# Which engine weights the experts' activation and which makes the low part of the gated rows

## The diff under test

VectorE now multiplies the activation by the token weights, right ahead of its product with the up part, and no longer makes the low part. GpSimd makes the low part of every unit, shared ones too, and no longer weights. Two waits are new: the product of unit k waits for the low part of unit k-3, since it overwrites the tile that GpSimd reads, and VectorE waits for the loaded weight rows.

```diff
@@ -1593,14 +1593,12 @@
             for b in range(2):
                 high_part(pool, b)
                 low_part(pool, b)
-            for k in range(UNITS):
+            for k in range(UNITS + 1):
                 b, n = divmod(k, NU)
-                if n < E:
-                    if n == 0:
-                        pool.wait_ge(s_cb[b % 2], 16 * (b // 2 + 1))
-                    pool.wait_ge(s_es, k + 1)
-                    g = eg[:, k % RING, :].rearrange("p (i t) -> p i t", t=P)
-                    pool.tensor_tensor(g, g, rows_of(1 - b % 2, n, n + 1), ALU.mult).then_inc(s_eu, 1)
+                if k:
+                    pool.wait_ge(s_eh, k)
+                    pool.tensor_tensor(epp[:, (k - 1) % RING, 1, :], ep[:, (k - 1) % RING, :],
+                                       epp[:, (k - 1) % RING, 0, :], ALU.subtract).then_inc(s_el, 1)
                 post_pool(pool, NBK + k)
                 if n == 5 and 0 < b < NB - 1:
                     pool.wait_ge(s_eg, NU * b)
@@ -1719,15 +1717,16 @@
                 post_freed(dve, NBK + k)
                 if b:
                     tail(b - 1, n)
-                if 1 <= k <= UNITS:
-                    dve.wait_ge(s_eh, k)
-                    dve.tensor_tensor(epp[:, (k - 1) % RING, 1, :], ep[:, (k - 1) % RING, :],
-                                      epp[:, (k - 1) % RING, 0, :], ALU.subtract).then_inc(s_el, 1)
                 if b < NB:
+                    dve.wait_ge(s_es, k + 1)
+                    if n == 0:
+                        dve.wait_ge(s_cb[b % 2], 16 * (b // 2 + 1))
                     if n < E:
+                        g = eg[:, k % RING, :].rearrange("p (i t) -> p i t", t=P)
+                        dve.tensor_tensor(g, g, rows_of(1 - b % 2, n, n + 1), ALU.mult).then_inc(s_eu, 1)
                         dve.wait_ge(s_eu, E * b + n + 1)
-                    else:
-                        dve.wait_ge(s_es, k + 1)
+                    if k >= RING:
+                        dve.wait_ge(s_el, k - RING + 1)
                     dve.tensor_tensor(ep[:, k % RING, :], up_bank[k % RING][:, :], eg[:, k % RING, :],
                                       ALU.mult).then_inc(s_ep, 1)
                 post_dve(dve, NBK + k)
```

## The program it belongs to

```python
combine = jnp.zeros((t, E), xt.dtype).at[jnp.arange(t)[:, None], topi].set(topv)
g = _silu(jnp.einsum('td,edh->eth', xt, exp_w1))
u = jnp.einsum('td,edh->eth', xt, exp_w3)
yexp = jnp.einsum('eth,ehd->etd', g * u, exp_w2)
routed = jnp.einsum('te,etd->td', combine, yexp)
shared = _silu(xt @ sh_w1) * (xt @ sh_w3) @ sh_w2
return (routed + shared).reshape(b, s, d)
```

## The kernel as it stood

| | before |
|---|---|
| median time | 1143.3 us |
| the profiled execution | 1145.97 us, its span 1144.2 us |
| mean granted TensorE clock | 0.971 |
| PE busy | 1046.1 us (91%) |
| DVE busy | 893.0 us (78%) |
| ACT busy | 674.2 us (59%) |
| POOL busy | 508.9 us (44%) |
| chain that ended last | PE 66%, DVE 22%, ACT 5%, issue 5% |

### Its profile

How to read it: one execution, slowest core, us unless ns; L and a number is a source line. 1 busy time by engine, 2 the same in 40 slices (tenths; PEclk the granted TensorE clock), 3 DMA queues, 4 the chain that set the end, 5 groups by cost and what they waited for, 6 DMA issues and landing times.

```text
span 1144.2 us, 26739 instructions
## 1 busy us (share of the span) xinstructions
PE 1046.1 (91%) x9288; PEld 768.4 (67%) x9288; DVE 893.0 (78%) x2042; ACT 674.2 (59%) x1645; POOL 508.9 (44%) x466
## 2 busy tenths in 40 slices
PE   3868699999999999999998988889998999899997
PEld 3545567777777776677765766657765677677774
DVE  4588779889877778887788777897779877877764
ACT  2454355555555666667665756757674766565563
POOL 2036423313333455522212237768876554466452
PEclk9788789999999999999999999999999999999999
DMA  9982323323333334322222144133333052213320
GB/s 298 372 359 79 106 80 120 122 72 111 111 107 102 110 117 121 110 76 73 71 64 61 55 116 129 47 97 103 103 101 99 13 159 83 83 52 117 95 81 19
DMA packets 83587, 125.76 MB, mean 110 GB/s; under 512 B 9089, under 2 KB 65921, under 8 KB 79361
## 3 DMA queue, kind: packets, MB, share of 16 engines
q1 hardware_dynamic: 73216, 98.86, 28.4%
q0 software_dynamic: 10240, 25.18, 6.9%
HBM read 71.32 MB, written 52.69 MB: 108 GB/s over the span
## 4 chain that ended last, share of the span: by engine, by line
PE 66%; DVE 22%; ACT 5%; issue 5%; DMA 0%; SPq 0%; POOL 0%; DVEq 0%; ACTq 0%; POOLq 0%
PE bank L1375 9%; PE wide L1400 8%; PE bank L1445 7%; PE bank L1648 6%; PE bank L1638 6%; PE wide L1638 6%; PE bank L1428 4%; DVE epp L1724 3%; PE bank L1437 3%; PE bank L975 3%; PE bank L1362 2%; DVE kvw L1731 2%; PE bank L968 1%; PE bank L1389 1%; PE bank L1382 1%
## 5 line engine op out<-in xcount | busy, mean ns | idle before, releaser
L1603 POOL TENSOR_TENSOR kvw<-kvw,hq 128x512 f32<-128x512 f32 x128 | 172.0, 1344 | 155.9 <-ACT kvw L1691 154.5
L1487 DVE SCALAR_TENSOR_TENSOR att<-reach,endrel,wide 128x1024 f32<-128x1024 f32 x160 | 204.8, 1280 | 42.7 <-PE wide L1400 38.9
L252 POOL DMA_INDIRECT routed_rows<-hq,idxs x128 | 129.3, 1010 | 194.1 <-DVE att L1487 146.9
L899 POOL DMA_INDIRECT gst<-attended_rows,idxs x128 | 134.0, 1047 | 176.9 <-DVE att L1487 75.8
L1724 DVE TENSOR_TENSOR epp<-kvw,epp 128x512 fp32r<-128x512 f32 x160 | 137.2, 857 | 88.0 <-ACT epp L1699 85.8
L1648 PE MATMUL bank<-epp,w2p 128*128 128x512 f32 x480 | 163.4, 449 | 11.3 <-DVE epp L1724 11.2
L1375 PE MATMUL bank<-kvw,turned 128*128 x320 | 141.6, 525 | 8.8 <-ACT turned L1284 5.2
L1699 ACT ACTIVATE epp<-kvw 128x512 fp32r<-128x512 f32 x160 | 100.5, 628 | 82.1 <-DVE kvw L1731 80.2
L1638 PE MATMUL bank<-hp,w1p 128*128 128x512 f32 x480 | 138.9, 398 | 0.0
L1638 PE MATMUL wide<-hp,w3p 128*128 128x512 f32 x480 | 138.6, 397 | 0.0
L1691 ACT ACTIVATE kvw<-bank 128x512 f32<-128x512 f32 x160 | 94.7, 592 | 67.0 <-PE wide L1638 66.5
(11 more groups left out here) (265 smaller groups left out, 1890.2 us busy)
## 6 DMA issues: line engine op xcount, KB each, us to landing
hq<-weight_rows SPq DMA_DIRECT2D x16, 2048.0 KB, 10.0
routed_rows<-zero SPq DMA_DIRECT2D x4, 5120.0 KB, 24.2
rows<-routed_rows SPq DMA_DIRECT2D x80, 256.0 KB, 2.8
attended_rows<-ob SPq DMA_DIRECT2D x80, 128.0 KB
out<-fin SPq DMA_DIRECT2D x16, 256.0 KB, 2.3
routed_rows<-hq,idxs POOLq DMA_INDIRECT x128, 2.4
gst<-attended_rows,idxs POOLq DMA_INDIRECT x128
hq<-in_ew SPq DMA_DIRECT2D x3, 512.0 KB, 6.6
```

The costliest lines, as they stand in the source:

```text
L252: pool.indirect_dma_start(hs[s], bass.IndirectOffsetOnAxis(idxs[:, t, k:k + 1], 0), hq[:, t, :], None, bounds_check=BLOCKS[s] * P - 1, oob ...
L899: pool.indirect_dma_start(gst[:, u, k, :], None, orow[s], bass.IndirectOffsetOnAxis(idxs[:, t, k % TOPA:k % TOPA + 1], 0), bounds_check=BL ...
L1487: dve.scalar_tensor_tensor(out=att[:, n % 2, :, :], in0=reach[:, :, :].rearrange("p a c -> p (a c)").unsqueeze(1) .to_broadcast([P, 4, 2 * ...
L1603: pool.tensor_tensor(g, g, rows_of(1 - b % 2, n, n + 1), ALU.mult).then_inc(s_eu, 1)
```

## On the chip

Slower: a run takes 0.86% more time than it did.

The changed kernel takes 1155.2 us (median of 11 runs, 1152.7 to 1160.8) beside 1145.2 us for the kernel before in 11 runs (1141.4 to 1150.1). The ratio is 1.0086, with a 95% interval of 1.0059 to 1.0114: slower by some 10 us. Run again later, beside the last experiments, it had a ratio of 1.0083 (1.0050 to 1.0116).

A forecast was written before the change was run, and what follows sets the result against it. TensorE bounds the experts' stage from about 1000 us; from 700 to 1000 us VectorE is part of what holds it up. Of some 24 us idle TensorE about 10 come back: 1143.3 - 10 = 1133 us, range 1121 to 1147.

The forecast's parts named there:

- Only the mixed half can change: Experts' stage: only 700 to 1000 us can shorten, with some 24 us of idle TensorE; from about 1000 us TensorE is full.
- VectorE's wait for ScalarE's high part goes away: VectorE, experts' stage: its low part's waits, 85.8 us in all, give way to a wait for the silu, long done.
- "That stays": VectorE and GpSimd operations on SBUF alone shut each other out (VectorE's took 1.79 us); unchanged, as the weighting is such again.
- The 28 us of low parts saved on VectorE: VectorE, experts' stage: 32 shared units cost it nothing in place of 32 low parts of 0.86 us, 28 us.
- The rival: Late GpSimd low parts delay TensorE's down product, 1 us for some 10 batches: 1153 us; chance of slower (over 0.3%) 0.20.

## Afterwards

### Why the prediction was wrong

It forecast 1133 us, 10 less than before, within 1121 to 1147; the kernel took 1155 us, 10 more. The main cause is that VectorE is held up by GpSimd's `tensor_tensor` for longer than before, in the stretch where VectorE sets the pace: 49 us above its undisturbed time in the first five of the 16 batches, where it was 22, while the stage lost 10.1 us there. Part of these 10.1 us, 4.6 by estimate, is TensorE at a lower granted clock, which followed waits for VectorE.

- **Only the mixed half can change (the first nine batches, with later batches' work between the units), and VectorE holds it up there: right.** The first five batches of the experts' stage grew by 10.1 us, the next four by 1.1, and what comes after them, where TensorE is full, stayed within 0.1 us.
- **VectorE's wait for ScalarE's high part goes away: right, but too large a gain for it.** From 690 to 1000 us VectorE waited 48.2 us for the high part before; after, it waits 20.3 us for the silu ahead of the weighting, which I had called long done. When GpSimd's part of a unit was replaced by fills of nearly the same length that read nothing, in each kernel, the stage took 443.1 us in the old order and 441.1 us in the new one, with ratios of 0.9822 and 0.9786 to the kernel before. So the new order is worth 2 us by the traces and about 4 by the ratios (intervals overlap), not 10. Both of these kernels leave the part out that GpSimd computed, so this is the worth of the order and not of a finished kernel.
- **"That stays", on the two engines shutting each other out: this is the step that failed.** I had a row in which VectorE's 0.69 us took 1.79, and put the change in this cost at nothing because the weighting is again an operation on SBUF alone. The cost depends on when the two meet. GpSimd's operation used to begin with the silu; the change starts it 0.7 us or more after VectorE's product, over the weighting and the small operations that follow. In the first five batches nearly the same number of VectorE instructions is held under it (40 before, 41 after), but GpSimd has 0.96 us left on average when they begin, in place of 0.58. VectorE's time above undisturbed went from 22 to 49 us there. Without GpSimd's reading the stage is 17.4 us shorter in the old order and 30.6 in the new: the difference of 13.2 us, less the 2.0 won, is the loss of 11.2 us in the stage.
- **A step that the prediction left out: TensorE's clock.** In the changed kernel three stretches of 3.4 us were granted 1.2 GHz in place of 2.4, each right behind an idle of 2.1 us in which TensorE waited for VectorE; the kernel before has none in these batches. TensorE's busy time grew from 169.9 to 176.1 us in them and its idle time from 18.4 to 22.3.
- **The 28 us of low parts saved on VectorE: overtaken.** It does have 32 instructions fewer, and is busy 22.2 us longer over the span.
- **The rival, late low parts from a loaded GpSimd, 1153 us: the right time by the wrong mechanism.** TensorE's matmuls wait 4.4 us in all for low parts, and waited 11.2 us before, when VectorE made them. With a fourth product tile, which lets VectorE run one unit further ahead of them, the stage took 471.6 us for 471.7. With fills in place of the low parts, of nearly the same length and begun by the same wait, the kernel took 1123.3 us.

The cause is shown from the other side too: with the weights multiplied into the up part, in its PSUM bank, so that VectorE's weighting has one operand in SBUF, the changed kernel took 1142.5 us, a ratio of 0.9949 to the kernel before in place of 1.0083 on the same chip. Its stage is 16.4 us shorter than the changed kernel's, more than the change had lost. Here the weighting is not held up, while the small operations still are, and TensorE's granted clock in the first five batches is 1.00 again, so that part of the 16.4 us is the clock's.

The Trainium skill has the rule for this in "SBUF — State Buffer", section "Who interferes with whom": a VectorE instruction with two SBUF inputs contends with a GpSimd instruction that reads SBUF, and not with one that only writes it. The runs agree on both counts: 995 ns against 690 with one input in PSUM, and 760 when GpSimd's part was only written (what is left above 690 falls to GpSimd's other reading operations, by my reading of the timeline and not by a run).

What stays open: how much of the 11.2 us is due to the weighting and how much to the small operations. The sums say 9 us more excess on the first and 18 on the rest, in the first five batches; no run freed the small operations alone. Nor did a run part the direct delay from the lower clock behind it: the 4.6 us are worked out from the length of the slow stretches, and each stage but that of the changed kernel was traced once.

### What to carry to other kernels

When two engines exclude each other, ask what each is doing at the moment the other begins, not how many such instructions there are: a wait or a PSUM read that looks idle may be what the other engine's long operation hides under. A short operation on SBUF that comes behind a 1.3 us one of GpSimd can cost nearly all of that length (1.16 us for one of 0.17). If VectorE is full, give each of its large operations one operand in PSUM, here by choosing which of three factors is multiplied first, provided that no bank is held longer for it. And look at TensorE's granted clock beside its idle time: here three waits of 2.1 us for VectorE were each followed by 3.4 us at half the clock, which cost more than the added idle time shows.

### What was not expected of the hardware

- A held VectorE instruction took what GpSimd had left, and then its own time less some 0.13 us: a `tensor_scalar` on 32 numbers a partition, 0.18 us alone, ended 0.05 us behind GpSimd's `tensor_tensor` (1.09 us for the longest), and all of the 42 weightings that began under a low part ended 0.55 us behind it or later. 62 products with one operand in PSUM that began under the low part took their 0.68 to 0.69 us.
- A fill that reads nothing does hold up `tensor_scalar`. In the changed kernel with fills the one on 4 numbers still took 865 ns on average, where `tensor_tensor` was nearly free. The Trainium skill, in the same section of "SBUF — State Buffer", has `tensor_scalar` among the instructions that can take the shared pair in a two-port mode, which fits this; no run here varied its mode.

```profile
L1144 DVE TENSOR_SCALAR var<-mv 128x4 f32<-128x4 f32 x8 | 6.9, 865 | 0.3
```

- Operations were held up under a gather as well, if GpSimd's low part came right behind it: L1066 began at 817.03 under one, and ended at 819.07, just after the low part behind the gather. In the changed kernel this happened to L1066 four times, to L1144 (the `tensor_scalar` on 4 numbers) once and to the weighting twice, 1.7 to 2.3 us each. One weighting passed in the same place, and so did most L1066 in the kernel before, so why these are held is open.

```profile
816.66 1.01 POOL L899 DMA_INDIRECT gst<-attended_rows,idxs  x1 [0.16 <-issue]
817.69 1.32 POOL L1600 TENSOR_TENSOR epp<-kvw,epp 128x512 fp32r<-128x512 f32 x1
```

```profile
817.03 2.04 DVE L1066 SCALAR_TENSOR_TENSOR tmp<-tmp,var 128x36 f32<-128x36 f32 x1
```
